# A four-layer graph network on one core: node degrees counted for outgoing edges alone, incoming totals by scans, and the scatter of places moved into the dense stage

## The edit

1. Degree stage: one `hot_lo`, one `hot_hi`, one `ps_deg`, for sources alone; `deg` becomes `[P, NCOL]`. `edge_row` and the 196 scatters into `PLACE` leave the stage; SP now waits that the write of `own_row` has landed.
2. Dense stage: GpSimd's unit n < 28 makes 7 tiles of `edge_row` by a small iota and scatters them (7 indirect DMAs, two alternating semaphores); units 28 to 93 do 6 gathers `place<-PLACE` instead of 4 in every unit. The degree copy moves one column.
3. Pass one: before group 0, VectorE and TensorE compute `deg_in`, the in-degree total at each edge, with segmented scans along the sorted edges (edge weights turned to rows, scan forward inside each tile, carry across tiles in one row, then the same backward), and `norm` uses it in place of `aim[..., 265]`.

```
-            for t in range(T):                      # degree stage, GpSimd
-                nc.gpsimd.indirect_dma_start(out=PLACE, in_=edge_row[:, t, :], ...).then_inc(placed, 16)
-            pool.wait_ge(placed, 16 * T)
...
-            for k in range(2):                      # degree stage, VectorE, per tile
-                V.tensor_scalar(hot_lo[:, at.slot, t, k, :], iota_f[:, 0:P], lo_f[k][:, col], ...)
-                last = V.tensor_scalar(hot_hi[:, at.slot, t, k, :], iota_f[:, 0:NCOL], ...)
+            V.tensor_scalar(hot_lo[:, at.slot, t, :], iota_f[:, 0:P], lo_f[:, col:col + 1], ...)
+            last = V.tensor_scalar(hot_hi[:, at.slot, t, :], iota_f[:, 0:NCOL], ...)
...
+            def scatter_places(n):                  # dense stage, GpSimd, units 0 to 27
+                hold(pool, placed[n % 2], 16 * GS * (n // 2), pp)
+                nc.gpsimd.iota(edge_row[:, n % 2, :, :], [[P, GS], [0, PW]], base=N + n * SE,
+                               channel_multiplier=1).then_inc(s["edge"], 1)
+                pool.wait_ge(s["edge"], n + 1)
+                for t in range(GS):
+                    nc.gpsimd.indirect_dma_start(out=PLACE, in_=edge_row[:, n % 2, t, :], ...)
...
+                if at.n < NS: scatter_places(at.n)
+                else: find_places(at.n - NS)        # 3 tiles, 6 gathers
+                fetch_targets(at.n)
```

The new work at the head of pass one, VectorE's side (TensorE answers each `then_inc(d[...])` with 2 to 4 small transposes in `ph.turned`; `same` comes by two DMAs from `PEN`):

```
+    def across(sums, turned, over, back, forward):
+        dve.wait_ge(d[turned], 1)
+        link(V.tensor_copy(pair_row[...], small_ps[0:1, 0:2 * T]))
+        V.tensor_tensor_scan(out, pair_row[:, 0, ::step], pair_row[:, 1, ::step], 0.0, ALU.mult, ALU.add).then_inc(d[over], 1)
+        dve.wait_ge(d[back], 1)
+        link(V.tensor_copy(into[:, :], small_ps[0:TB, 0:2]))
+    dve.wait_ge(same_in, 32)
+    link(V.tensor_scalar(same, same, -1.0, None, ALU.is_ge)); V.tensor_reduce(pair[:, 0, :], before, min)
+    for k in range(2): V.tensor_tensor_scan(total[:, k, :], before[:, k, :], wide_ps[...], 0.0, ...)
+    V.tensor_copy(pair[:, 1, :], total[:, :, P - 1]).then_inc(d["sums"], 1)
+    across("sums", "sums_turned", "tile_sums", "carry_turned", True)
+    for k in range(2): V.tensor_tensor_scan(total[:, k, :], before[:, k, :], wide_ps[...], into[:, k:k + 1], ...)
+    V.tensor_reduce(pair[:, 0, :], after, min); ends = (1 - after) * total
+    for k in range(2): V.tensor_tensor_scan(total[:, k, ::-1], after[:, k, ::-1], ends[:, k, ::-1], 0.0, ...)
+    V.tensor_copy(pair[:, 1, :], total[:, :, 0]).then_inc(d["ends"], 1)
+    across("ends", "ends_turned", "tile_ends", "end_turned", False)
+    for k in range(2): V.tensor_tensor_scan(total[:, k, ::-1], after[:, k, ::-1], ends[:, k, ::-1], into[:, k:k + 1], ...)
+    dve.wait_ge(d["filled_turned"], 1); link(V.tensor_copy(deg_in[:, :], wide_ps[:, 0:T]))
...
                             V.tensor_tensor(norm[:, a * GS:(a + 1) * GS], ph.got[:, a % SLOTS, :, 264],
-                                            ph.aim[:, a % SLOTS, :, 265], ALU.mult)
+                                            deg_in[:, a * GS:(a + 1) * GS], ALU.mult)
```

## What the kernel has to compute

```
deg_out = segment_sum(edge_weight, src)      # per node
deg_in  = segment_sum(edge_weight, dst)      # per node
norm    = edge_weight * rsqrt(deg_out[src] * deg_in[dst] + 1e-12)   # per edge
```

## The kernel as it stood

| | us |
|---|---|
| median of 3 runs | 6289.37 |
| the profiled execution | 6292.06 |
| its span | 6290.3 |
| degree stage | 74.98 to 378.97 |
| dense stage with its barrier | 378.97 to 2162.46 |
| pass one | 2162.46 to about 2938 |

### Its profile

One profiled execution on the slowest core, in us unless ns is written; L12 is line 12 of the kernel. 1 busy time (PEld: TensorE's weight loads), 2 busy tenths in 40 slices (PEclk: granted clock), 3 DMA queues, 4 the chain that ended last, 5 costly groups with the idle time before them and its releaser, 6 DMA issues. The chain is left out here.

```text
span 6290.3 us, 77723 instructions
## 1 busy us (share of the span) xinstructions
PE 4785.3 (76%) x21346; PEld 3471.1 (55%) x21346; DVE 4772.2 (76%) x14040; ACT 2938.3 (47%) x7426; POOL 3282.5 (52%) x2885
## 2 busy tenths in 40 slices
PE   4978888888888468885677778888866665996665
PEld 2556666666666345653456545555544444665554
DVE  6968888888888666663899947777768987885554
ACT  0037777777777434442344435565543333442111
POOL 3753333433333388883888734444424433454777
PEclk9989999999999778887788889999987777998887
DMA  1026666666666434442577744555436764443444
GB/s 52 5 89 242 244 242 243 242 242 245 245 245 243 166 119 140 134 137 80 194 259 243 262 143 147 151 153 156 150 109 206 245 229 142 143 144 122 145 157 137
DMA packets 645059, 1099.55 MB, mean 175 GB/s; under 512 B 82346, under 2 KB 465250, under 8 KB 644505
## 3 DMA queue, kind: packets, MB, share of 16 engines
q1 hardware_dynamic: 525462, 838.30, 38.8%
q0 software_dynamic: 119168, 256.28, 13.6%
HBM read 525.18 MB, written 577.35 MB: 175 GB/s over the span
## 5 line engine op out<-in xcount | busy, mean ns | idle before, releaser
L892 PE MATMUL mm<-w,tt 128*128 128x264 f32 x3136 | 736.5, 389 | 0.8 <-ACT tt L936 0.8
L848 POOL DMA_INDIRECT xd<-in_x_dram,index x196 | 205.3, 1047 | 933.9 <-DMA XD<-xd 902.2
L1374 POOL DMA_INDIRECT aim<-F,index x392 | 597.4, 1524 | 119.5 <-issue 118.8
L892 PEld LDWEIGHTS mm<-w,tt 128*128 128x128 f32 x3136 | 585.7, 192 | 91.8 <-ACT tt L936 1.0
L1530 ACT ACTIVATE rows<-acc 128x260 f32<-128x260 f32 (+1 forms) x588 | 227.5, 387 | 752.3 <-PE acc L1521 752.3
L1374 POOL DMA_INDIRECT got<-F,index x392 | 486.9, 1242 | 131.1 <-issue 113.1
L1517 PE MATMUL acc<-got,sel 128*128 128x260 f32 (+1 forms) x1176 | 442.4, 464 | 96.6 <-DVE sel L1493 75.5
L882 PE MATMUL tp<-ident,h 128*128 128x128 f32 x1568 | 237.6, 285 | 335.5 <-ACT h L947 172.5
L857 POOL DMA_INDIRECT place<-PLACE,place_ix x392 | 403.0, 1028 | 105.8 <-issue 105.8
L892 PE MATMUL mm<-wl,tt 128*128 128x264 f32 x1568 | 417.3, 389 | 4.9 <-ACT tt L936 4.8
L2393 DVE SCALAR_TENSOR_TENSOR agg<-mask,agg,acc 128x128 f32<-128x128 f32 x784 | 237.7, 344 | 241.6 <-issue 145.4
(11 more groups left out here) (326 smaller groups left out, 13642.4 us busy)
## 6 DMA issues: line engine op xcount, KB each, us to landing
F<-f1o SPq DMA_DIRECT2D x97, 544.0 KB, 2.7
F<-f2o SPq DMA_DIRECT2D x97, 528.0 KB, 2.9
HL<-ho SPq DMA_DIRECT2D x97, 528.0 KB, 4.1
xin<-in_x_dram SPq DMA_DIRECT2D x97, 512.0 KB, 4.4
H<-h SPq DMA_DIRECT2D x97, 512.0 KB, 3.7
X<-x3o SPq DMA_DIRECT2D x97, 512.0 KB, 2.6
out_dram<-oo SPq DMA_DIRECT2D x97, 512.0 KB
drow<-DSTF SPq DMA_DIRECT2D x84, 448.0 KB
```

The source lines that it names most:

```text
L892: last = nc.tensor.matmul(mm[PAIR[stage, q]][:, r, 0:F2W], lhs[:, q, 2 * r + k, :], w[:, k, :], start=(k == 0), stop=(k == KB - 1))
L1374: nc.gpsimd.indirect_dma_start(out=buf[:, n % SLOTS, t, :], out_offset=None, in_=table, in_offset=bass.IndirectOffsetOnAxis(ap=index[:, n ...
```

## Measured

Faster: a run takes 2.5% less time than it did.

| | before | after |
|---|---|---|
| median, us (8 runs each) | 6289.17 | 6132.75 |
| lowest to highest | 6279.21 to 6293.76 | 6126.57 to 6136.73 |
| profiled execution, its span | 6292.06, 6290.3 | 6131.28, 6129.0 |

The ratio is 0.9752, with a 95% interval of 0.9742 to 0.9763: 156.4 us less. The forecast was 6141.6, 8.9 us above it.

The account below looks back on a forecast made before the run. TensorE, with GpSimd nearly equal, bounds the degree stage; a VectorE, ScalarE and TensorE ring bounds the dense stage. -153.2 + 3 + 1.5 + 0.9 = -147.8 us gives 6141.6, range 6128 to 6175.

Parts of the forecast that it names:

- -153.2: Degree stage: the dense stage starts at 225.7 instead of 378.97 us, a gain of 153.2 us (140.7 to 159).
- 136.5 us: Degree stage: TensorE's time for 392 instructions, 49 groups at 2.74 us plus 2.3 us at half clock; bounds 130.7 and 149.
- The hop term: Degree stage: with two slots, fill, multiply and 0.5 us of semaphore hops make 2.74 us a group instead of 2.62.
- both paths: Degree stage: TensorE's multiplying and GpSimd's scatters with drain are nearly equally long; both must go for the stage to shrink.
- +3: Dense stage: added GpSimd work hides in its wait for `XD`; VectorE's stretch costs 3 us, bounds 0 and 15.
- wrong if the early dense units are longer than the late ones: Dense stage: sign against the forecast of a 17.6 us period in early and late units alike.
- +1.5: Pass one: VectorE's totals delay GpSimd's first gathers, which set the start, by 1.5 us, bounds 0 and 3.4.
- +0.9: A dozen more semaphores to clear cost 0.9 us, below 1.2.
- (a): Rival, 9 in 100: GpSimd bounds dense units 0 to 27; at 1.5 to 1.7 us a DMA, 6158 to 6204 us.
- (b): Rival, 2 in 100: slower than before, port lock at full force in dense units with scatters; at 2.2 us a DMA, 6330.
- (c): Rival, 3 in 100: TensorE isn't granted full clock in the degree stage, 257 us instead of 136.5, total 6262.
- (d): Rival, 3 in 100: pass one's totals don't hide in VectorE's idle time, +5 to +15 us, 6147 to 6157.

Follow-up runs that it names:

- run 5: Changed kernel with four slots of one-hot matrices in the degree stage instead of two: 6136.8 us, ratio 0.9743 to the kernel before.
- run 1: Changed kernel with the 196 scatters and the large iota back in the degree stage: 6297.53 us, ratio 1.0001 to the kernel before.
- run 2: Kernel before with only the scatters moved to the dense stage, both degrees still on TensorE, no totals: 6270.02 us, ratio 0.9959.
- run 10: Changed kernel with 98 spare indirect DMAs added in the degree stage, writing to a table nobody reads: 6139.55 us.
- Run 4: Changed kernel with each dense-stage scatter done twice, the second into a spare table: 6256.03 us, ratio 0.9933 to the kernel before.
- run 3: Changed kernel without the incoming totals at the head of pass one: 6141.22 us, ratio 0.9757 to the kernel before.
- run 7: Changed kernel with the chain of incoming totals run twice in a row in pass one: 6144.77 us, ratio 0.9755 to the kernel before.

## Looking back

### Why the prediction held, and which terms missed

**Degree stage, -153.2 predicted, -154.5 measured.** VectorE's loop starts at 86.30 where 84.5 was said, but the whole stage began 1.77 us later (76.75 for 74.98): the same to 0.05 us. TensorE's start, 88.80, likewise stands for 87.05. Its 136.5 us were 135.1. The 0.12 us a group for the hops of two slots were 0.09 by run 5, which removes them, and the 2.3 us for a start at half the pace were 1.6 (5 instructions instead of 7). The hop term was a little large, its cause right, though the profile shows it as a longer group and not as the wait of 0.1 us that was announced: 17.67 of TensorE's 17.7 us of idle time lie before its first group. That both paths had to go is shown by runs 1 and 2: 0 and 24 us alone. The drain's 6.83 us weren't paid anywhere else: the dense stage is no longer. Why it was 6.83, the prediction didn't say, and the runs don't settle it: the drain rises with the number of DMAs up to 98 and not beyond.

**Dense stage, +3 predicted, -1.0 measured, scatter ±2.** The work is hidden, and the 4 us of remaining cover said for a unit are 4.4. The +3 for a stretch of VectorE was mis-sized: TensorE, VectorE and ScalarE show the same busy times as before, the unit the same 17.61 us. The step failed in whom it lets pay. In the dense stage GpSimd's own DMAs grow, by 0.08 to 0.10 us in the mean, and `oo` keeps its 1.22 or 1.23 us. The sign "wrong if the early dense units are longer than the late ones" was badly put: with the last units counted, the early ones are longer in both kernels (17.61 against 17.17 and 17.14). What bears on the change is that units with and without scatters have the same 17.6 us. In the degree stage VectorE's do grow beside DMAs: from run 2 to the earlier trace rows by 392 x (33 + 36) ns = 27 us over 196, the 0.14 us a DMA that was assumed. But it isn't a constant of a DMA: run 10 has 8.4 us over 98, 0.09 each, and run 1, whose `hot_hi` kept its 417 ns, 2.7 us beside some 87 DMAs, 0.03 each.

**Pass one, +1.5 and +0.9 predicted, -4.2 measured, scatter larger than both.** The chain took 12.1 us for 15.4 estimated. The small parts were cheaper: a pair of scans of 128 took 0.73 to 0.86 us where 0.88 was assumed, and the five waits for TensorE took 0.91, 0.42, 0.90, 0.42 and 0.68 us where 1.3 was. The delay of the gathers didn't come, and `lg` stands at 26.9 us as before. One gather of fourteen started during a scan of two SBUF inputs (2022.40, the scans from 2021.92 to 2022.66), and it took 0.06 us longer; that no other did is the luck of the timing, which the prediction didn't work out. The +1.5, taken from one gather beside a scan of 2.01 us, is wrong. The semaphores' 0.9 us is below what these runs resolve.

**The sum**, -147.8, was 8.6 us short of the -156.4. 1.3 is the degree stage, 5.4 are the three small losses that didn't show; the rest is the scatter of the other phases.

**The rivals.** (a) GpSimd as the bound needs 1.5 us a DMA; it was 1.12. The Trainium skill ("SBUF — State Buffer", section "SBUF: two separate sides") has one of the two engines blocked for a whole instruction, when VectorE works in a mode with two ports or has two inputs in SBUF while GpSimd's instruction reads there. Single DMAs show it (2.02 us at 400.61) and the cast of 6.93 us beside the iota most of all; cast and shift have one input, so they bear on the block as such and not on the case of two inputs that the estimate is for. That estimate, 1.6 us in the mean, is not met: a DMA meets such an instruction at the wrong moment 1 time in 8 (96 of 754), and not each time. Run 4 gives (a)'s mechanism its price: when 14 scatters fill the unit, it grows by 4.1 us. (b) would need 23.1 us a unit; even run 4 has only 21.75. (c) didn't come: 392 x 0.3275 = 128.4 us at the full clock, and the stage's multiplying took 135.1, not 257. The granted clock is 1.00 all the while (2.4 GHz, last but two of the columns; 100 to 220 us):

```profile
100.00:220.00 120.00, 120.00 (x354) 63.38 (x354) 107.97 (x354) 0.00 (x0) 0.00 (x0) 1.00 0.03 11
```

(d) fell with run 3 and, at twice the chain, run 7.

### What to carry to other kernels

When two engines end a stage at nearly the same time, cost the two removals together: each alone was worth 0 and 24 us here, both 154. Work can be moved under another engine's wait as long as the sum of one unit stays under the unit's period; count every DMA with its gap (1.12 + 0.3 us), and double the work once to see where the cover ends. Keep long GpSimd iotas away from VectorE's preparations at the head of a stage: moving two of them one stage earlier, with two slots more, gave another 0.26% (16 us, of which the degree stage shows 10.4).

### What the runs showed of the hardware that was not expected

- GpSimd's drain after indirect DMAs that had all landed: 0.04 us after none, 0.137 after 1, 2.34 after 28, 8.06 after 98, 6.83 after 196 (the same to the nanosecond in two kernels). Linear up to 98, and lower from 196 on: 6.58 after 392, and 5.30 and 6.75 after 784 in two executions of one kernel. Why is open.
- A cast of 392 elements takes 6.93 us when it starts beside an iota of 6.78, and 0.36 us alone.
- Beside long instructions of two inputs it is the DMA that waits (2.02 us for 0.98), with VectorE's own unchanged at 1.21, and only if it starts while the instruction runs or at most 0.03 us before; beside the short ones of the degree stage VectorE pays, and unevenly: 0.14, 0.09 or 0.03 us a DMA in three kernels.
